# Long TensorE stages of a software-pipelined kernel divided into 21 more turns, and the order of turns made anew

**Profiler page.** The page is one execution under the profiler, slowest core; times in us unless marked ns, Lnnn a source line. Parts: engine busy times, 40 slices in busy tenths (PEclk is TensorE's granted clock), DMA queues, the critical chain, the costliest instruction groups (busy, mean ns, idle before and its releaser), DMA issues.

```text
span 1490.0 us, 41484 instructions
## 1 busy us (share of the span) xinstructions
PE 1377.3 (92%) x16706; PEld 1151.5 (77%) x16706; DVE 953.9 (64%) x3696; ACT 739.8 (50%) x2134; POOL 385.5 (26%) x616
## 2 busy tenths in 40 slices
PE   4789999999999999999999999999999999997947
PEld 3567796978879797878979697887969788794836
DVE  5857666676666667766666766666666766654532
ACT  1265636546463645646463654646364564634421
POOL 2041405041230505033050504214050412303010
PEclk8699999999999999999999999999999999997957
DMA  9410000010000001010000001000000100000000
GB/s 283 158 55 1 31 8 31 2 37 2 14 26 8 31 2 37 2 37 3 8 31 8 31 2 37 3 8 31 9 31 1 37 2 5 3 4 2 1 5 4
DMA packets 29127, 38.44 MB, mean 26 GB/s; under 512 B 12927, under 2 KB 23081, under 8 KB 28937
## 3 DMA queue, kind: packets, MB, share of 16 engines
q1 hardware_dynamic: 28936, 35.80, 7.4%
HBM read 33.69 MB, written 2.10 MB: 24 GB/s over the span
## 4 chain that ended last, share of the span: by engine, by line
PE 77%; DVE 12%; ACT 6%; issue 4%; POOL 1%; DMA 0%; SPq 0%; POOLq 0%; DVEq 0%
PE psx L543 32%; PE psx L761 7%; PE psx L897 6%; PE psx L961 5%; PE psx L829 4%; PE psx L767 3%; PE psx L708 3%; PE psx L755 2%; PE psx L636 2%; ACT mask L1049 2%; PE psx L746 1%; PE psx L645 1%; PE psx L955 1%; DVE LC L1473 1%; PE psx L588 1%
## 5 line engine op out<-in xcount | busy, mean ns | idle before, releaser
L1070 ACT ACTIVATE LB<-LB,stat_b 128x257 f32<-128x257 f32 x256 | 128.5, 504 | 65.3 <-DVE stat_b L1377 64.4
L429 POOL TENSOR_TENSOR ve_c<-ve_c,mhalf 128x1 f32<-128x1 f32 x32 | 17.3, 541 | 529.3 <-DVE ve_c L1238 529.3
L761 PE MATMUL psx<-LB 128*128 128x257 f32 x512 | 137.6, 391 | 1.5 <-DVE XN_b L1394 0.7
L543 PE MATMUL psx<-KR,LB 128*128 128x64 f32 x1024 | 131.7, 272 | 2.9 <-DVE stat_b L1377 1.3
L543 PEld LDWEIGHTS psx<-KR,LB 128*128 128x128 f32 x1024 | 124.8, 191 | 7.7 <-DVE stat_b L1377 6.7
L1377 DVE CUSTOM_DVE_ANT_0 LB<-mask,psx 128x257 f32<-128x257 f32 x256 | 104.4, 421 | 36.2 <-PE psx L761 35.6
L897 PEld LDWEIGHTS psx<-LC 32*32 32x32 f32 x7680 | 85.6, 109 | 46.7 <-issue 28.5
L897 PE MATMUL psx<-LC 32*32 32x32 f32 x7680 | 103.9, 198 | 14.0 <-DVE LC L1510 6.7
L1029 ACT ACTIVATE LA<-psx 128x256 f32<-128x256 f32 x48 | 18.4, 384 | 177.6 <-PE psx L543 177.6
L761 PEld LDWEIGHTS psx<-LB 128*128 128x128 f32 x512 | 86.5, 189 | 19.3 <-issue 7.4
L543 PE MATMUL psx<-W1m,XNT_c 128*128 128x176 f32 x512 | 99.0, 316 | 0.0
(11 more groups left out here) (259 smaller groups left out, 3274.3 us busy)
## 6 DMA issues: line engine op xcount, KB each, us to landing
CT<-in_ctxT SPq DMA_DIRECT2D x32, 514.0 KB, 4.5
xin<-in_x SPq DMA_DIRECT2D x16, 128.0 KB, 2.1
LB<-in_W_o SPq DMA_DIRECT2D x1, 2048.0 KB, 10.6
out<-XC SPq DMA_DIRECT2D x16, 128.0 KB, 1.7
W1m<-in_W1T SPq DMA_DIRECT2D x1, 1408.0 KB, 6.8
W2m<-in_W2T SPq DMA_DIRECT2D x1, 1408.0 KB, 10.3
W3m<-in_W3T SPq DMA_DIRECT2D x1, 1408.0 KB, 13.8
segi<-in_itok SPq DMA_DIRECT2D x64, 0.5 KB, 3.6
```

What stands on the lines that cost most here:

```text
L543: last = mm(o, lhs(c), rhs(c), start=c == 0, stop=c == n - 1)
L761: mm(PB[:, q, 0:T], QT[:, b, (2 * pb + q) * P:(2 * pb + q + 1) * P], KT[:, b], start=True, stop=True).then_inc(s["s_ps"], 1)
L1070: act.activation(EX[k % 2][:, q], EX[k % 2][:, q], ACT.Exp, bias=stat["b"][:, m:m + 1], scale=-1.0, accum_out=stat["b"][:, m + 2:m + 3]).t ...
```

**Old kernel.**

| what | value |
|---|---|
| time, median of 3 runs | 1491.1 us (1490.26 to 1493.84) |
| the profiled execution | 1491.79 us, span 1490.0 us |
| TensorE busy | 1377.3 us, 92% of the span |
| VectorE, ScalarE, GpSimd busy | 953.9, 739.8, 385.5 us |
| chain that ended last | PE 77%, DVE 12%, ACT 6%, issue 4% |
| L1394 VectorE, one sum of b.o | mean 276 ns, x256 |
| L767 TensorE, one transpose of b.p | mean 276 ns, x512 |

**Computes.**

```python
x = x + L0_xattn(ln(x), ctx)     # decayed scan over ctx, mean, layer norm
x = x + L0_attn(ln(x))           # attention between the 256 channels
x = x + L0_ffn(ln(x))            # ternary weights, silu(h1) * h3, hidden 682
x = x + L1_xattn(ln(x), ctx, itok)  # 16 heads, latent keys (64), rope, mask by segment
x = x + L1_attn(ln(x))           # gated delta rule, 6 heads of 32, causal conv of 4 taps
x = x + L1_ffn(ln(x))            # 8 experts of 176, the best 2 by gate
...
# L1_ffn
for e in range(E):
    h = silu(einsum('btd,hd->bth', x, W1[e])) * einsum('btd,hd->bth', x, W2[e])
    y = y + w[..., e:e + 1] * einsum('bth,dh->btd', h, W3[e])
```

**Patch.** The generators on TensorE yield more often: a.keys in four turns instead of two, a.qk0 and a.av0 in two, b.up in four, c.qkv in five, each expert c.m in two, and each c.down in two. The stages of the other engines that use the result wait for the last of the new turns. The list of turns has a new order, for all engines. The instructions, their operands and their semaphores stay.

```diff
--- before.py
+++ after.py
@@ -32,16 +32,18 @@
 
 
 TURNS = """
-b.p2_1 c.onorm_scale b.o1 a.at0_3 c.oT b.s4 b.p3 b.p3_1 b.o2 c.out a.av0 b.s5 b.p4 c.scale1 a.av0_T b.p4_1
-b.o3 a.av0_out c.norm6 b.s6 c.route c.route_probs b.p5 c.m0 b.p5_1 c.m1 c.m2 c.m3 c.m4 b.o4 c.m5 b.s7 b.p6
-c.m6 b.p6_1 b.o5 d.stats a.scale3 c.m7 c.gT0 b.p7 b.p7_1 b.o6 c.gT1 a.normf c.gT2 b.o7 c.down0 a.up0 a.up0_1
-b.oT_last c.down1 d.pool0 b.up0 b.up1 c.down2 a.up1 c.stats0 c.scale0 a.up1_1 a.up2 d.pool1 d.scale c.norm5
-a.up2_1 c.qkv0 c.qkv1 d.rep c.gba c.softplus a.down0 a.down1 a.down2 c.decay b.stats b.kl b.keysT0 b.keysT1
-b.kleftT c.conv_a c.decays b.scale0 b.mask c.conv_b c.silu a.norm_in a.keys0 b.normq c.natural b.qc a.scale1
-a.stats2 a.keys1 c.kqT c.dts c.unit b.q0 a.scale2 b.rope0 b.q1 b.rope1 b.q2 c.kqT_1 a.norm0 a.krope0 c.gram
-c.mask a.krope1 a.qk0 a.v0 c.lz0 b.rope2 a.s0_0 c.lt0 b.q3 b.rope3 b.qT0 c.lz1 b.qT1 a.s0_1 c.lt1 b.qT2
-a.krope2 c.lz2 b.qT3 a.krope3 a.at0_0 c.lt2 a.at0_1 b.s0 c.apply0 b.s1 a.krope b.p0 b.p0_1 b.s2 a.klrope
-c.apply1 a.s0_2 b.p1 b.p1_1 c.apply2 b.o0 c.apply3 a.s0_3 a.at0_2 c.onorm b.s3 b.p2
+a.down1 c.decay a.down2 b.stats b.kl b.keysT0 c.conv_a b.keysT1 b.kleftT c.decays b.scale0 c.conv_b b.mask
+c.silu a.norm_in b.normq a.keys0 b.qc c.natural a.keys0_1 c.kqT c.dts a.scale1 c.unit a.stats2 b.q0 a.keys1
+a.keys1_1 a.scale2 b.rope0 b.q1 c.kqT_1 b.rope1 b.q2 c.gram b.rope2 c.mask a.norm0 a.krope0 b.q3 a.krope1
+a.qk0 a.qk0_1 b.rope3 a.v0 c.lz0 b.qT0 a.s0_0 c.lt0 b.qT1 c.lz1 b.qT2 a.s0_1 b.qT3 c.lt1 a.krope2 a.krope3
+a.at0_0 c.lz2 b.s0 c.lt2 a.at0_1 b.s1 b.p0 c.apply0 b.p0_1 a.krope a.klrope b.s2 c.apply1 a.s0_2 b.p1 b.p1_1
+c.apply2 a.s0_3 b.o0 c.apply3 a.at0_2 b.s3 b.p2 a.at0_3 c.onorm b.p2_1 b.o1 a.av0 c.onorm_scale c.oT b.s4 b.p3
+c.out b.p3_1 b.o2 a.av0_1 c.scale1 b.s5 c.norm6 d.stats b.p4 b.p4_1 b.o3 c.route b.s6 b.p5 c.route_probs
+a.av0_T b.p5_1 c.m0 c.m0_1 b.o4 c.m1 a.av0_out b.s7 b.p6 c.m1_1 b.p6_1 c.m2 c.m2_1 c.m3 c.m3_1 b.o5 c.m4
+a.scale3 b.p7 b.p7_1 c.m4_1 c.m5 c.m5_1 b.o6 a.normf c.m6 c.m6_1 c.m7 c.m7_1 c.gT0 c.gT1 b.o7 a.up0 c.gT2
+c.down0 c.down0_1 b.oT_last c.down1 b.up0 a.up0_1 b.up0_1 c.down1_1 c.down2 b.up1 d.pool0 b.up1_1 c.down2_1
+c.stats0 a.up1 c.scale0 a.up1_1 d.pool1 a.up2 d.scale c.norm5 a.up2_1 c.qkv0 c.qkv0_1 c.qkv0_2 c.qkv1 c.qkv1_1
+d.rep c.gba c.softplus a.down0
 """.split()
 
 
@@ -607,6 +609,8 @@
                     else:
                         pe.wait_ge(s["kleft"], nth(t))
                     for b in range(2 * half, 2 * half + 2):
+                        if b % 2:
+                            yield f"a.keys{half}_1"
                         for tc in range(2):
                             last = chunks(PA[:, 1 - half, (b % 2 * 2 + tc) * P:(b % 2 * 2 + tc + 1) * P],
                                           lambda c: CT[:, c, b, tc * P:(tc + 1) * P], lambda c: WK[:, c], DC)
@@ -620,7 +624,9 @@
                 pe.wait_ge(s["keys_ev"], nth(t, 1, 2))
                 if t == 0:
                     pe.wait_ge(s["ld_a0"], 16 * 3)
-                chunks(PA[:, 0], lambda c: XNT["a"][:, c], lambda c: Wqk0[:, c], DC).then_inc(s["qk0_ps"], 1)
+                mm(PA[:, 0], XNT["a"][:, 0], Wqk0[:, 0], start=True, stop=False)
+                yield "a.qk0_1"
+                mm(PA[:, 0], XNT["a"][:, 1], Wqk0[:, 1], start=False, stop=True).then_inc(s["qk0_ps"], 1)
                 yield "a.v0"
                 for f in range(DC):
                     last = chunks(PA[:, 1, f * P:(f + 1) * P], lambda c: Wv0[:, c, f * P:(f + 1) * P],
@@ -661,6 +667,8 @@
                 yield "a.av0"
                 pe.wait_ge(s["at"], nth(t, BT - 1, BT))
                 for f in range(DC):
+                    if f:
+                        yield "a.av0_1"
                     for b in range(BT):
                         last = mm(PA[b * S:(b + 1) * S, 0, 0:D], VT0[:, f, b * S:(b + 1) * S], AT0[:, b * DC + f],
                                   start=f == 0, stop=f == DC - 1, tile_position=(0, b * S))
@@ -822,8 +830,8 @@
                 yield "b.oT_last"
                 output_T(STEPS - 1)
                 for hp in range(XH // 2):
-                    if hp % 4 == 0:
-                        yield f"b.up{hp // 4}"
+                    if hp % 2 == 0:
+                        yield f"b.up{hp // 4}" + "_1" * (hp % 4 // 2)
                     if hp == 0:
                         pe.wait_ge(s["oT"], nth(t, STEPS - 1, STEPS))
                     last = mm(PB[:, 0, 0:D], OT[:, hp], WVO[:, hp],
@@ -844,6 +852,8 @@
                     if part == 0:
                         pe.wait_ge(s["lnT_c"], nth(t, 0, 2))
                     for f in range(3 * part, min(3 * part + 3, QKVC)):
+                        if f % 3:
+                            yield f"c.qkv{part}_{f % 3}"
                         last = chunks(PC[:, part, (f % 3) * P:(f % 3 + 1) * P],
                                       lambda c: Wqkv[:, c, f * P:(f + 1) * P], lambda c: XNT["c"][:, c], DC)
                     last.then_inc(s["cv_ps"], 1)
@@ -945,6 +955,8 @@
                     if e > 2:
                         pe.wait_ge(s["m_g"], nth(t, e - 3, NE))
                     for j, Wm in enumerate((W1m, W2m)):
+                        if j:
+                            yield f"c.m{e}_1"
                         last = chunks(PC[:, e % 3, j * EH:(j + 1) * EH], lambda c: XNT["c"][:, c],
                                       lambda c: Wm[:, c, e * EH:(e + 1) * EH], DC)
                     last.then_inc(s["m_ps"], 1)
@@ -958,6 +970,8 @@
                     if c % 4 == 0:
                         yield f"c.down{c // 4}"
                         pe.wait_ge(s["gT"], nth(t, c // 4, 3))
+                    elif c % 2 == 0:
+                        yield f"c.down{c // 4}_1"
                     last = mm(PC[:, 2, 0:D], GT[:, c], W3m[:, c], start=c == 0, stop=c == MHC - 1)
                 last.then_inc(s["residual_ps_c"], 1)
 
...
@@ -982,7 +996,7 @@
             def lane_a(t):
                 u = t % 2
                 for half in range(2):
-                    yield f"a.keys{half}"
+                    yield f"a.keys{half}_1"
                     act.wait_ge(s["keys_ps"], nth(t, half, 2))
                     if half == 0 and t > 1:
                         act.wait_ge(s["o_ps"], nth(t - 2, STEPS - 1, STEPS))
@@ -1152,7 +1166,7 @@
                 act.wait_ge(s["rdiff"], nth(t))
                 act.activation(stat["c"][:, 25:26], stat["c"][:, 24:25], ACT.Tanh, scale=0.5).then_inc(s["rtanh"], 1)
                 for e in range(NE):
-                    yield f"c.m{e}"
+                    yield f"c.m{e}_1"
                     act.wait_ge(s["m_ps"], nth(t, e, NE))
                     act.activation(MT[:, e % 3], PC[:, e % 3, 0:EH], ACT.Tanh, scale=0.5).then_inc(s["m_tanh"], 1)
                 for g in range(3):
@@ -1576,7 +1590,7 @@
                         dve.wait_ge(s["route"], nth(t, 6, 7))
                     dve.scalar_tensor_tensor(MG[:, e * EH:(e + 1) * EH], MU[:, e % 3], cs[:, 48 + e:49 + e],
                                              PC[:, e % 3, EH:2 * EH], MUL, MUL).then_inc(s["m_g"], 1)
-                yield "c.down2"
+                yield "c.down2_1"
                 dve.wait_ge(s["residual_ps_c"], nth(t, 1, 2))
                 dve.tensor_tensor(XC[t % 2][:], XC[t % 2][:], PC[:, 2, 0:D], ADD).then_inc(s["residual_c"], 1)
 
```

More of the change, by code:

```diff
@@ L992, in lane_a @@
                 norm_T(t, "a", 0, PA[:, 1])
-                yield "a.qk0"
+                yield "a.qk0_1"
                 act.wait_ge(s["qk0_ps"], nth(t))
@@ L1020, in lane_a @@
                     probs_T(b)
-                yield "a.av0"
+                yield "a.av0_1"
                 act.wait_ge(s["avn_ps"], nth(t))
@@ L1101, in lane_c @@
                 for part in range(2):
-                    yield f"c.qkv{part}"
+                    yield f"c.qkv{part}_{2 - part}"
                     act.wait_ge(s["cv_ps"], nth(t, part, 2))
@@ L1416, in lane_b @@
                 outputs(STEPS - 1)
-                yield "b.up1"
+                yield "b.up1_1"
                 dve.wait_ge(s["residual_ps_b"], nth(t))
```

**Forecast.** TensorE was taken to bound the kernel; 0.4, 0.3 and twice 0.15 made +1.0 us per tile, +16 us in 16 tiles, about 1507 us. Two thirds of the rise gave 1501 us, range 1480 to 1517.

**Outcome.** About level: a run takes 0.49% more time than it did.

The kernel with the new turns took 1500.41 us, median of four runs (1495.70 to 1501.43), against 1492.47 us before (four runs, 1490.26 to 1494.19). The ratio is 1.0049 with a 95% interval of 1.0031 to 1.0068, so it is slower by half a per cent, 7.9 us. The list of turns grew from 149 to 169, that is by 20 and not by 21.

A forecast was written before the change was run, and what follows sets the result against it.

The forecast's parts named there:

- took two thirds of it: Whole kernel: small shifts in the queues of VectorE and ScalarE may absorb some of +16 us, so 1501 us, not 1507.
- The gap ahead of b.s6: Between b.o3 and b.s6: only c.route stands where a.av0_out and c.norm6 stood, about +0.3 us per tile.
- The gaps at the delta rule's products: At c.lz1 and c.lz2: a 0.44 us stage against 0.6 us for VectorE's subtraction and hand-over, +0.15 us each.
- The stretch from b.kleftT to c.gram: Holds nearly all listed idle time; a chain off TensorE sets its end and a.norm0 moves out: +0.4 us per tile.
- a new order can only win back idle time: On TensorE, no matmul removed or added: at most 2.2 us x 16 = 35 us to win, any amount to lose.
- The rival that waits only move: Theory B in follow-ups: TensorE must wait somewhere for the same VectorE and ScalarE chains; tile stays 86.0 us; no chance given.

**Why the prediction was right, and where it was not.**

The prediction of 1501 us, 10 us above before, was right in direction, and lies 0.6 us from the measured 1500.4 (7.9 us above 1492.5). Its main argument held: TensorE bounds the steady part, no matmul went away, and a new order had at most 2.2 us of idle time per tile to win and could lose more. But that the size fits is luck. The prediction added up 1.0 us per tile (0.4 for a stretch of waits, 0.3 for one gap, 0.15 for each of two more) and took two thirds of it. Of these terms only the 0.3 was right in size; a stretch forecast as a loss was a win, and a loss that it did not see, at a.av0, made up for it.

The times per tile below are from TensorE's part of the trace: of a steady tile (the shortest that recurs, 85.43 us before and 86.03 after), and of a stage from its first start to that of the next stage.

**The main cause.** The new order costs 1.0 us in every tile behind the delta rule's last product (c.apply3), and wins back 0.4 us ahead of it. With the order of before put back behind c.apply3 and the new order kept in front of it, the kernel took 1483.8 us against 1493.3 for before, run beside it, ratio 0.9926, and a tile 85.02 us instead of 86.03. So that part costs 1.0 us per tile, and the first part wins 0.4 us against the order of before (85.43 us). In the mean over all tiles but the last, in which longer tiles count, the loss is 1.0 us too, but the win 0.2 us. Most of the loss stands at one product, a.av0: with its neighbours it took 0.97 us more, and 0.34 us were won beside it.

**The gap ahead of b.s6: right.** The prediction gave 0.3 us, since only the small routing product stood between b.o3 and the scores that need its sums. c.route and b.s6 took 1.56 us together against 1.23, so 0.33 us. With half an expert moved in between, 0.14 us per tile came back, which supports the place; the kernel's time (1497.2 us, the same ratio to before as the new order's) did not tell.

**The gaps at the delta rule's products: smaller.** 0.15 us each was predicted ahead of the second and third level, as the difference of 0.6 us for VectorE's subtraction and its hand-over and a stage of 0.44 us between. The 0.6 us was about right: the stages between (b.qT1 and a.at0_0) took 0.65 and 0.61 us. The term that was mis-sized is the 0.44: before, where these stages left no such gap, they took 0.59 and 0.53 us from start to start. So the gaps are 0.06 and 0.09 us.

**The stretch from b.kleftT to c.gram: wrong.** The prediction said that a chain of ScalarE, GpSimd and VectorE sets the end of this stretch, in which most of TensorE's listed waits lay. The step that failed is "the order of these engines stays nearly the same in the new turns, so the wall time of this stretch stays"; with 0.41 us of TensorE's work (a.norm0) moved out of it, that gave +0.4 us per tile. The stretch took 13.64 us instead of 14.17, 0.53 less, and a.norm0 cost 0.27 us in its new place. The step held up to c.natural: 6.32 us in all kernels, whatever TensorE did in it. Behind it, the new list puts c.unit ahead of a.stats2. VectorE then no longer makes the heads' unit keys wait behind three statistics instructions, and c.kqT_1 comes 5.79 us behind c.natural instead of 6.33. With that one pair of turns swapped back the tile took 0.75 us more and the kernel 1508.1 us. That pair changes the order on VectorE and GpSimd alone; the prediction looked at the order on TensorE and took that of the others as nearly the same. Over the whole first part, up to c.apply3, the stages sum to 0.3 to 0.4 us less, not 0.4 more.

**What the prediction did not see: a.av0.** It cost most, and in two ways.

- Waiting. c.onorm was moved behind the maxima of b.s3 in VectorE's queue. Its sum, a power of 1.35 us on GpSimd and a product then ended 0.48 us after TensorE had come to c.oT, which transposes the result. With the two turns of the normalisation put back, the wait at c.oT went, another of 0.25 us came ahead of a.av0, and a tile was 0.24 us shorter (1495.8 us).
- Dividing. a.av0 works on 128*32 tiles of the array, most stages around it on 128*128. In two separate turns the shape changes twice as often. Done alone in the order of before, on TensorE only and with no new wait, this cost 0.32 us per tile and 5.3 us in all (1497.1 against 1491.8, ratio 1.0036). In the profile it shows as a larger start-to-start time of the stage ahead (0.09 us), of the stage behind (0.10) and of the two halves (0.14), and none of it is listed as a wait. This is one reason why the listed waits fell while the tile grew. It also means that the prediction's "a new order can only win back idle time" is too narrow: the order changes the time of the same products too. The Trainium skill, page "TensorEngine Tiling (Array Packing)", Key Properties, says that changing the tiling mode drains TensorE; the trace agrees, with about 0.1 us more at each border of the added part.

The terms per tile, from start-to-start times: a.av0 with the wait at c.oT +0.76 and its neighbours b.p3_1, b.o2 and c.oT +0.21, the wait ahead of b.o1 and b.s4 -0.34, c.route and b.s6 +0.33, the first part -0.33. They sum to +0.63 against a measured +0.60. The last term is smaller than the 0.54 us won ahead of c.kqT_1, since a.norm0 is paid for behind the stretch.

**The rival that waits only move.** It has some truth. Putting back part of the order made new waits at the border: with the turns from c.apply3 to b.s5 put back b.s5 and the wait behind it took 0.55 us more (1497.9 us), and with those up to b.s7 put back about 1.3 us of wait stood ahead of b.s7 (1505.7 us, slower still). But it is not a law that the sum stays: with all turns behind c.apply3 put back, 1.0 us per tile was gone for good.

**The division itself.** For stages whose turns are adjacent in the list, all engines get the same instructions in the same order, so nothing can change. In the new list c.qkv, a.qk0, a.keys1, the first part of c.down and six of the experts are of this kind. The forecast did not use this.

**What stays open.** Why the routing stage keeps 0.11 us with the filler behind it. In every profile some tiles, mostly every second one, are longer by an idle time at the delta rule's small products (c.lz2 or c.lt2) that no engine released. The longest was 0.8 us in both profiles with the first part of before (the kernel before, and the one with a.av0 apart), and 0.9 to 1.5 us in the seven with the new first part; that the order causes this is not shown. Nor was it found why the last stretch of the kernel got shorter. Both keep a tile's difference times 16 from giving the kernel's: 0.60 us and 7.9 us for the new order, -0.41 us and -9.5 us with the order of before behind c.apply3.

**What to carry to other kernels.**

When one list sets the order of all engines, cost a change for each engine's queue by itself: the pair of names that changed places on VectorE and GpSimd (0.75 us per tile) weighed more than dividing a.av0 on TensorE (0.32 us). Keep products with small tiles in one piece, and let the work that is divided be of the common shape. To test a part of an order, put back a part whose borders make few new neighbours, and compare the time of one steady tile, which here recurred within 0.02 us in several tiles of a profile, while the runs of one kernel spread by up to 7 us. Then look at the mean tile too, since some tiles are longer, and not equally often.

**What the runs showed of the hardware.**

A drop of the clock in the steady part was not expected. In the profile of the new order TensorE's granted clock fell from 2.4 to 1.2 GHz (0.50) for 3.4 us, 1.1 us behind a start of c.natural. Columns: length, busy time of PE, PEld, DVE, ACT, POOL, clock, DMA share, GB/s.

```profile
316.60:320.00 3.40, 2.06 (x15) 1.42 (x14) 2.36 (x6) 1.79 (x6) 2.91 (x1) 0.99 0.00 0
320.00:323.40 3.40, 3.40 (x13) 2.36 (x12) 2.17 (x8) 1.57 (x4) 3.32 (x5) 0.50 0.00 0
```

Before it fell, TensorE was busy for 2.06 of 3.40 us, with no single gap above 1.1 us. That tile took 88.27 us instead of 86.04: 1.4 us of it lies between c.natural and c.kqT_1, where the clock was low, and 0.9 us is the idle time at c.lz2 that other tiles have too. The profile with the turns from c.apply3 to b.s5 put back has three such drops, and so has the one with a.stats2 ahead of c.unit. The profiles of before and of the kernel with the order of before behind c.apply3 have none between 300 and 1340 us. In how many executions of the new order it happens was not measured, and it is no part of the 0.60 us per tile.
